# Padding pairs of an expert layer get slots and output rows of their own, and their zeros are written early

### What is the reference?

```python
x = x + layernorm(x) @ W          # W (256 x 256): edge weights scattered at (src, dst)
xn = layernorm(layernorm(x)) * gamma + beta
top_vals, top_idx = top_k(xn @ Wr + br, 2)
w_full = one_hot(top_idx, 8) weighted by softmax(top_vals)
for e in range(8):
    h = gelu(xn @ W1[e] + b1[e])
    y = y + (h @ W2[e] + b2[e]) * w_full[..., e, None]
x = x + y
```

### Which lines change?

The table gets seven padding pairs of 256 slots each (the most that can occur), each with its own metadata, so each padding pair adds to 256 output rows of its own; the DRAM output grows from 12,756 to 14,548 rows, of which the first 12,500 are returned. The wait table gives a padding pair no wait for the scatters just before it. The zeros for these rows and slots (16 blocks and 14 blocks of 128 rows of 1 KB, from one broadcast block, and 1,792 rows of 16 bytes of metadata) are issued right after the x loads of group 1, no longer behind the last weight load; two GpSimd instructions at the start prepare the metadata, and VectorE has one more small step for the wait table.

```diff
-SPARE = 2
+FILLERS = NPAIR - -(-2 * N // PAIR)
 TABLE = NPAIR + 7
-SLOTS = E * CAP + SPARE * P
+SLOTS = E * CAP + FILLERS * PAIR
-OUT_ROWS = N + PAIR
+OUT_ROWS = N + (FILLERS + 1) * PAIR
...
+        blank = sb("blank", [P, 2 * FILLERS, META], F32)
...
             sp.wait_ge(table_ready, 1)
             for h in range(2):
                 load_x(1, 1, h)
+            sp.wait_ge(s_const, 4)
+            blanks = slots[E * CAP:SLOTS, :].rearrange("(n p) d -> p n d", p=P)
+            sp.dma_start(out[N:OUT_ROWS, :].rearrange("(n p) d -> p n d", p=P),
+                         filler[:, 0:1, 0:D].to_broadcast([P, 2 * (FILLERS + 1), D])).then_inc(filled, 16)
+            sp.dma_start(blanks[:, :, 0:D], filler[:, 0:1, 0:D].to_broadcast([P, 2 * FILLERS, D])).then_inc(filled, 16)
+            with nc.allow_non_contiguous_dma(reason="four values a row"):
+                sp.dma_start(blanks[:, :, D:ROW], blank[:, :, :]).then_inc(filled, 16)
             for u in range(2):
                 turn_over(u, u)
...
-            sp.wait_ge(s_const, 4)
-            sp.dma_start(out[N:OUT_ROWS, :].rearrange("(n p) d -> p n d", p=P), filler[:, :, 0:D]).then_inc(filled, 16)
-            sp.dma_start(slots[E * CAP:SLOTS, :].rearrange("(n p) d -> p n d", p=P), filler[:, :, :]).then_inc(filled, 16)
             sp.wait_ge(tables_ready, 1)
...
-            sp.wait_ge(filled, 16 * (E + 2))
+            sp.wait_ge(filled, 16 * (E + 3))
...
+            pool.memset(blank[:, :, 1:META], 0.0)
+            pool.iota(blank[:, :, 0:1].rearrange("p n a -> p (n a)"), pattern=[[P, 2 * FILLERS]], base=N + PAIR, channel_multiplier=1, allow_small_or_imprecise_dtypes=True)
...
-            v.tensor_scalar(tile_i[:, 1, :], tile_row[0:1, :], float(E * CAP), None, ALU.min).then_inc(tables_ready, 1)
+            v.tensor_scalar(tile_i[:, 1, :], tile_row[0:1, :], float(SLOTS - PAIR), None, ALU.min).then_inc(tables_ready, 1)
...
-            t.then(v.scalar_tensor_tensor(out=since[:, :], in0=tile_e[0:1, :], scalar=float(E), in1=since[:, :], op0=ALU.is_lt, op1=ALU.mult))
+            t.then(v.tensor_scalar(tmp_t[0:1, :], tile_e[0:1, :], float(E), float(SLOTS), ALU.is_ge, ALU.mult))
+            t.then(v.tensor_tensor(since[:, :], since[:, :], tmp_t[0:1, :], ALU.add))
             v.tensor_scalar(turn_i[:, :], since[:, :], float((YB - 1) * PAIR), 16.0, ALU.is_lt, ALU.mult).then_inc(turns_ready, 1)
```

More of the change, by code:

```diff
@@ L591, in _ @@
                 pool.wait_ge(x1_out[h], 16 * (GROUPS + h))
-            pool.wait_ge(filled, 16 * (E + 2))
+            pool.wait_ge(filled, 16 * (E + 3))
             pool.wait_ge(turns_ready, 1)
```

### Where does the old version spend its time?

One profiled execution on the slowest core, in us unless ns is written; L12 is line 12 of the kernel. 1 busy time (PEld: TensorE's weight loads), 2 busy tenths in 40 slices (PEclk: granted clock), 3 DMA queues, 4 the chain that ended last, 5 costly groups with the idle time before them and its releaser, 6 DMA issues. The chain is left out here.

```text
span 1030.5 us, 25462 instructions
## 1 busy us (share of the span) xinstructions
PE 902.1 (88%) x6852; PEld 864.3 (84%) x6853; DVE 738.3 (72%) x2300; ACT 635.6 (62%) x1325; POOL 608.7 (59%) x463
## 2 busy tenths in 40 slices
PE   4658898989874189999999999999999999999991
PEld 3547777777763189999999999999999999999991
DVE  6767999999856257777777777777777777777760
ACT  2726666666651157667766677667776677766760
POOL 4131777777777614585656565656655655656553
PEclk9689898989875589999999999999999999999996
DMA  6034767777654644565545554555545554555542
GB/s 184 1 108 106 244 214 235 216 238 220 200 191 160 199 112 74 83 107 83 87 82 90 91 85 78 87 86 93 87 82 82 94 91 77 87 84 96 87 62 31
DMA packets 96200, 121.46 MB, mean 118 GB/s; under 512 B 15240, under 2 KB 73776, under 8 KB 96028
## 3 DMA queue, kind: packets, MB, share of 16 engines
q0 software_dynamic: 39904, 53.56, 30.5%
q1 hardware_dynamic: 55944, 66.55, 22.8%
q10 hardware_dynamic: 308, 0.85, 0.3%
HBM read 51.93 MB, written 68.98 MB: 117 GB/s over the span
## 5 line engine op out<-in xcount | busy, mean ns | idle before, releaser
L588 POOL DMA_INDIRECT out_dram<-ysb,yid x210 | 385.9, 1837 | 278.9 <-ACT ysb L1461 125.2
L783 PE MATMUL psum<-xh,w1s 128*128 128x256 f32 x1680 | 308.7, 284 | 0.0
L783 PEld LDWEIGHTS psum<-xh,w1s 128*128 128x128 f32 x1680 | 256.2, 189 | 0.0
L572 POOL DMA_INDIRECT slots<-arena_z,pos x196 | 197.6, 1008 | 91.6 <-issue 57.9
L796 PE MATMUL psum<-w2l,hh 128*128 x840 | 237.0, 282 | 0.0
L796 PE MATMUL psum<-w2h,hl 128*128 x840 | 236.9, 282 | 0.0
L796 PE MATMUL psum<-w2h,hh 128*128 x840 | 236.2, 281 | 0.0
L783 PE MATMUL psum<-xl,w1s 128*128 128x256 f32 x840 | 234.3, 279 | 0.0
L1247 DVE TENSOR_TENSOR hl<-hact,hh 128x512 fp32r<-128x512 f32 x210 | 145.8, 694 | 86.2 <-ACT hh L1305 85.8
L1305 ACT ACTIVATE xh<-psum 128x512 fp32r<-128x512 f32 x105 | 62.8, 598 | 200.6 <-PE psum L770 200.6
L1444 ACT ACTIVATE hact<-psum,b1T 128x256 f32<-128x256 f32 x420 | 174.8, 467 | 12.8 <-PE psum L783 2.8
(11 more groups left out here) (189 smaller groups left out, 1086.2 us busy)
## 6 DMA issues: line engine op xcount, KB each, us to landing
zin<-slots SPq DMA_DIRECT2D x105, 260.0 KB
arena_x<-in_x_dram SPq DMA_DIRECT2D x14, 512.0 KB, 5.3
out_dram<-arena_s SPq DMA_DIRECT2D x14, 512.0 KB
arena_x<-in_x_dram SPq DMA_DIRECT2D x13, 384.0 KB, 4.7
out_dram<-arena_s SPq DMA_DIRECT2D x13, 384.0 KB
stage_all<-in_L_ffn_W_dram SPq DMA_DIRECT2D x19, 256.0 KB, 3.1
out_dram<-ysb,yid POOLq DMA_INDIRECT x210, 4.3
slots<-arena_z,pos POOLq DMA_INDIRECT x196
```

The costliest lines, as they stand in the source:

```text
L572: pool.indirect_dma_start(slots[:, :], bass.IndirectOffsetOnAxis(ap=pos[b][0:n, k, s:s + 1], axis=0), zg[b][0:n, s, :], None).then_inc(sen ...
L588: pool.indirect_dma_start(out[:, :], bass.IndirectOffsetOnAxis(ap=yid[u % MB][:, n:n + 1], axis=0), ysb[u % YB][:, n, :], None, compute_op ...
L783: last = nc.tensor.matmul(bank[2 + 2 * b + q][:, m * PAIR:(m + 1) * PAIR], w1s[b][:, w, k, hb * P:(hb + 1) * P], xs[b][:, k * PAIR:(k + 1) ...
```

### What were the times without the change?

| | us |
|---|---|
| median of 3 runs | 1032.91 (1032.13 to 1033.24) |
| span of the profiled execution | 1030.5 |
| PE busy | 902.1 (88%) |
| DVE busy | 738.3 (72%) |
| ACT busy | 635.6 (62%) |
| POOL busy | 608.7 (59%) |

### What happened to the run time?

Run time stayed within half a per cent, down by 0.46%.

| | before | with the change |
|---|---|---|
| median, first set (15 runs each) | 1031.90 us | 1028.19 us (1025.03 to 1030.34) |
| ratio, 95% interval | | 0.9954 [0.9943, 0.9964] |
| second set, another time (21 and 11 runs) | 1031.88 us | 1029.04 us (1027.84 to 1030.45) |
| ratio, 95% interval | | 0.9975 [0.9966, 0.9984] |
| span of the profiled execution | 1030.5 us | 1023.3 us |

By these ratios the change makes the kernel faster by 4.7 us in the first set and 2.6 us in the second (by the medians 3.7 and 2.8 us); the two intervals do not overlap.

What follows compares the result with a forecast made beforehand. It took two places to set the time: the last pair's wait for earlier scatters and the dispatch's start behind the zeros. -6.7 + 2 = about -4.7 us gave 1028.2 us, range 1025.0 to 1032.5.

Steps and rivals of the forecast that it cites:

- wait at the end gone: End of the kernel: the last pair, with rows of its own, no longer waits for earlier scatters; 6.5 to 7 us less.
- zeros delay the dispatch: Start of the dispatch: 3.93 MB of zeros ahead of group 2's load; estimated 2 us of delay, not won back.
- The end: Last pair: waits for ScalarE alone, first half issued at about 1011 instead of 1017.97; pairs before it already through.
- The zeros' way through the queue: SP's queue: zeros take 13.9 us at 283 GB/s; group 2's statistics start near 80 to 81 instead of 75.01.
- What that delay costs: VectorE: 4.33 us of slack before the add at 80.74; 2 us of delay remain and shift the dispatch's end.
- That zeros cost nothing where they stood: Premise: 3.93 MB of zeros move to the dispatch's start from a place where they cost nothing.
- The way to slower that was named: Start of the dispatch: short rows and zeros hold the queue some 7 us longer, dispatch shifts 9 us, 1035.5 us; slower 0.08.

### Why was the prediction right in its time, and which of its steps were wrong?

**Main cause.** The kernel is faster because the padding pairs at the end no longer wait for each other. Before the change the last pair was issued 7.6 to 7.8 us after ScalarE began its last scaling, with the change 2.2 us: 5.4 to 5.6 us less. With only these waits put back, and all else of the change kept, the kernel took 1.0016 [1.0006, 1.0026] of the time before, and the last pair was issued 7.7 us after the last scaling began, as before. Part of the gain is given back because the new metadata block shifts the buffers behind it by 224 bytes: the shift alone, in the kernel before, cost 1.0016 [1.0005, 1.0026]. Without the shift the change takes 0.9944 [0.9932, 0.9956], with it 0.9954 [0.9943, 0.9964] in one set of runs and 0.9975 [0.9966, 0.9984] in another.

The prediction said 1028.2 us, and 1028.19 was measured. Its sum was -6.7 us at the end and +2 us at the start of the dispatch, taken from a time before of 1032.91 us. That the total came out so close is luck: neither term had its size, a third was missing, and the kernel before, timed beside the change, took 1031.90 us, so that the medians differ by 3.7 us and not by 4.7 (2.8 us in the second set). The errors cancel in part: a gain too large by 1.1 to 1.3 us, a cost too large by about 2, a cost of 0.7 to 3.1 that was missing, and a time before that was 1.0 us too high. By steps:

| step | said | measured |
|---|---|---|
| wait at the end gone | -6.7 us | -5.4 to -5.6 us |
| zeros delay the dispatch | +2 us | 0.1 to 0.5 us to the first send against the unchanged copy; traces without zeros ahead differ by 0.4 |
| buffers shifted by 224 bytes | not seen | +0.7 and +3.1 us in traces; alone 1.0016, about +1.7 us |

- **The end: right mechanism, too large.** The prediction let the last pair wait for ScalarE alone, be issued 0.8 us after the last scaling begins, and held that the pairs before it are then through. This step failed: it takes 2.2 us. Even the pair before, for which GpSimd was waiting, is issued 1.3 us after its scaling begins (1007.23 and 1005.91 us). And that pair is not through: GpSimd needs 1.87 us for each half, so the last two pairs come 2.85 us apart on ScalarE but 3.74 us apart on GpSimd. With the wait gone the next limit is GpSimd's issue, and the rows for it, 1.57 us and 0.30 us idle, stood in the profile before.
- **The zeros' way through the queue: right.** The loads do come late behind the 3.93 MB of zeros; in the trace this shows as a late issue by SP, 15.24 us after the start of GpSimd's weight remainders instead of 6.03. Group 2's statistics were forecast to start 5 to 6 us later; they start 4.7 us later (22.15 against 17.41 us by the same count). With the 1 KB zeros written twice it was 10.64 us more, which for 3.93 MB is 369 GB/s, where the prediction used the queue's average of 283.
- **What that delay costs: wrong.** The step that failed is that the add behind the statistics would be pushed back by 2 us, and the dispatch with it. The prediction's own parts, 5 to 6 us of delay less 4.33 us of slack, give 0.7 to 1.7 us and not 2. And the slack was read from an execution in which TensorE's first product took 2.82 us. With the product at 3.62 us, as in the nine other traces, an unchanged copy of the kernel before among them, in which the granted clock was still 0.50 during all of it, the slack is 5.55 us, and the add waits for ScalarE and TensorE. The copy, which has no zeros ahead, starts its add at 24.35 us and its sends at 44.22; the change starts its add at 24.35 in both its traces, and its sends at 44.29 and 44.66 (44.72 with the buffers unshifted). Two other kernels without zeros ahead start their sends at 44.48 and 44.62. The zeros use up all but 0.7 to 0.8 us of the slack. The timed runs agree: with the buffers unshifted the change gains 5.8 us (0.9944 of 1032.21; 4.5 to 7.0 by its interval, from six runs), about the 5.4 to 5.6 us at the end, and the change with the waits put back takes as long as the kernel before with the shift alone, 1.0016 both. A cost of about 1 us is not ruled out by them. Doubled, they put the first send 10 us later, and the kernel at 1.0067 [1.0050, 1.0085] of the time before. The 2 us seemed to come true in the first pair of traces, 44.29 against 42.06, by luck: the clock rose early in the one trace of the kernel before that they were read from.
- **That zeros cost nothing where they stood: true only of the small ones.** This premise was about the 0.5 MB that the kernel before wrote there, and for these it holds: SP had issued it by 336.97 us and then waited for the tables until 338.13. The 3.93 MB of the change, put back behind the last weight load, made the kernel slower than before, 1.0042 [1.0028, 1.0056]: the first pair was loaded 10.89 us after the last send instead of 3.49. Moving them early avoids that.
- **The last stage: not seen.** The prediction has no term for the stage of 105 pairs, whose instructions are unchanged. All the same a round of four pairs, by the starts of ScalarE's scalings, took 24.466 us in both traces of the kernel before, and 24.49 or 24.59 us in all six traces of kernels with the new block in its place. With the block behind all other buffers it took 24.466 us, in the kernel before with nothing but an unused block of that size 24.494 us. The granted clock was 1.00 in all of these. So the addresses set the pace. The same program, the change, ran at 24.493 in one trace and 24.586 in the next; that is 2.4 us over 26 rounds, and would fit the two ratios 0.9954 and 0.9975. Their mean granted clocks are alike, 0.918, but the timed runs have no traces, so this link is argued and not shown. Which buffer matters, and how an address acts on TensorE's pace, stays open.
- **The way to slower that was named: not seen, and its sum is off.** The prediction put a dispatch 9 us late at 1035.5 us; its own terms, 1032.91 - 6.7 + 9, give 1035.2. With the zeros doubled the dispatch was 10 us late and the kernel took 1037.86 us.

The traces' terms add up: from the unchanged copy (span 1028.7) to the second trace of the change (1028.3), on one chip, the dispatch starts 1.31 us later, its first send another 0.44, the sends take 0.02 longer, the way to the first scatter 0.11, the last stage 3.05, and the end is 5.39 shorter: -0.46 us, and the spans differ by -0.4. The first pair of traces differed by 7.2 us because the one with the change also reached the dispatch 1.62 us earlier and needed 2.25 us less from its first send to its last (253.8 us, where all other traces of the study show 255.1 to 256.1). No run ties either to the change.

### What carries over to other kernels?

A chain of waits behind the last useful work is worth taking away whole, but price it by the next limit, here the issue time of the engine that was waiting. A slack read from a single trace can be a draw where the granted clock changes beside it; take a second trace of the same kernel before a term of 2 us rests on it. A new buffer belongs behind the ones that the long loop reads, or its effect on their addresses has to be measured: 224 bytes gave back 0.7 to 3.1 of 5.5 us here.

### What did the runs show of the hardware?

- The pace of TensorE's loop here depends on where buffers lie: a shift of the later buffers by 224 bytes a partition and nothing else changed a round of four pairs from 24.466 to 24.494 us, with identical instructions in the loop, TensorE busy all the time and a granted clock of 1.00. Kernels with the shift showed 24.49 us in five traces and 24.59 in two, those without it 24.466 in all three.
- Rows of 16 bytes: 1,792 of them (28 KB) held up the load behind them by 3.05 us (22.15 against 19.10, where the other traces with the same zeros and these rows ahead show 22.06 to 22.53). The Trainium skill, "DMA: Bandwidth & Descriptors", section "Specifications", gives 512 bytes as the least transfer for line rate. The two sizes here agree with that in direction, the 1 KB rows at 369 GB/s and the 16-byte rows at 28 KB / 3.05 us, about 9 GB/s; no run has rows in between.
- SP can be held up in issuing: behind the zeros its issues took 4.24, 4.74 and 4.55 us in a row, and 11.04 us once with the zeros doubled, where a store and a load took 0.37 and 0.51 us a little later (81.97 and 82.39). So the store of group 0 was issued at 66.62 us where the zeros' first issue was at 57.03. What SP waits for there is not shown.
